# A graph layer's node update: eight groups to a loop pass, and groups visited by quarters

## The edit

The order of visits takes one group of each of four quarters of the nodes in turn (0, 24, 48, 72, 1, 25, ...; the last two groups come last). The register loads of the ranges fetch eight groups at a time, not four, and the loops of all four compute engines in the second part have eight groups to a pass (the loop of SyncE keeps four). Waits on counts of constants go up to match the added transfers and one added iota. The buffers stay four deep.

```diff
@@ -30,12 +30,12 @@
 UNITS = len(GROUP_OF)
-HALF = GROUPS // 2
+QUARTER = GROUPS // 4


 def turn_of(g):

-    return 2 * g if g < HALF else 2 * (g - HALF) + 1
+    return 4 * (g % QUARTER) + g // QUARTER if g < 4 * QUARTER else g

@@ -162,7 +162,7 @@
-                self.regs = [eng.alloc_register(f"{name}_range{i}") for i in range(8)]
+                self.regs = [eng.alloc_register(f"{name}_range{i}") for i in range(16)]
@@ -178,8 +178,8 @@
                     self.eng.reg_mov(count, 1)
-                self.eng.wait_ge(s_rng, 48)
-                self.eng.load(self.regs, ranges[0:1, 0:8])
+                self.eng.wait_ge(s_rng, 96)
+                self.eng.load(self.regs, ranges[0:1, 0:16])

@@ -192,15 +192,23 @@

+            def run(self, total, body):
+
+                def eighth(g, turn, use):
+                    self.turn = turn
+                    body(g, turn % 4, 2 * use + turn // 4)
+
+                run_steps(self.eng, total, 8, GROUPS, 8, eighth)
+
             def visit(self, g, slot, regular, more, before=None):

                 eng = self.eng
-                if slot == 0 and at_least(g, 1):
-
-                    n = 8 if below(g, GROUPS - 3) else 2 * (GROUPS - g)
+                if self.turn == 0 and at_least(g, 1):
+
+                    n = 16 if below(g, GROUPS - 7) else 2 * (GROUPS - g)
                     eng.load(self.regs[0:n], ranges[0:1, bass.ds(g * 2, n)])
-                lo = eng.snap(self.regs[2 * slot], min_val=0, max_val=ET - 2)
-                hi = eng.snap(self.regs[2 * slot + 1], min_val=2, max_val=ET)
+                lo = eng.snap(self.regs[2 * self.turn], min_val=0, max_val=ET - 2)
+                hi = eng.snap(self.regs[2 * self.turn + 1], min_val=2, max_val=ET)
                 if before is not None:
@@ -327,9 +335,12 @@
                 sp.wait_ge(s_rng, 16)
-                for h in range(2):
-                    sp.dma_start(ranges[:].rearrange("o (u h c) -> o u h c", h=2, c=2)[:, :, h, :],
-                                 rng_d[h * HALF:(h + 1) * HALF].rearrange("(o u) c -> o u c", o=1)).then_inc(s_rng, 16)
+                for h in range(4):
+                    sp.dma_start(ranges[:, 0:8 * QUARTER].rearrange("o (u h c) -> o u h c", h=4, c=2)[:, :, h, :],
+                                 rng_d[h * QUARTER:(h + 1) * QUARTER].rearrange("(o u) c -> o u c", o=1)
+                                 ).then_inc(s_rng, 16)
+                sp.dma_start(ranges[:, 8 * QUARTER:], rng_d[4 * QUARTER:].rearrange("(o g) c -> o (g c)", o=1)
+                             ).then_inc(s_rng, 16)
                 sp.dma_start(early_d, early_i[0:len(EARLY)]).then_inc(s_early, 16)
@@ -403,7 +414,10 @@
                 pool.iota(node_i, [[1, 4], [4, P]], base=0, channel_multiplier=0).then_inc(s_cst, 1)
-                pool.iota(minus_i[:], [[-W, HALF], [-HALF * W, 2]], base=0, channel_multiplier=0).then_inc(s_cst, 1)
+                pool.iota(minus_i[:, 0:4 * QUARTER], [[-W, QUARTER], [-QUARTER * W, 4]], base=0, channel_multiplier=0
+                          ).then_inc(s_cst, 1)
+                pool.iota(minus_i[:, 4 * QUARTER:], [[-W, GROUPS - 4 * QUARTER]], base=-4 * QUARTER * W,
+                          channel_multiplier=0).then_inc(s_cst, 1)
                 pool.memset(ident[:], 0.0).then_inc(s_cst, 1)
@@ -434,7 +448,7 @@
-                dve.wait_ge(s_cst, 5)
+                dve.wait_ge(s_cst, 6)
@@ -864,7 +878,7 @@
-                    sp.dma_start(out[2 * use + slot // 2 + HALF * (slot % 2)], out_o[:, slot, :]
+                    sp.dma_start(out[use + QUARTER * slot if below(g, 4 * QUARTER) else g], out_o[:, slot, :]
@@ -908,7 +922,7 @@
-                run_steps(pool, GROUPS, 4, GROUPS, 4, body)
+                tiles.run(GROUPS, body)
@@ -961,7 +975,7 @@
-                run_steps(dve, GROUPS + 4, 8, GROUPS, 4, body)
+                tiles.run(GROUPS + 4, body)
@@ -1012,7 +1026,7 @@
-                run_steps(act, GROUPS + 2, 4, GROUPS, 4, body)
+                tiles.run(GROUPS + 2, body)
@@ -1060,7 +1074,7 @@
-                run_steps(pe, GROUPS + 3, 8, GROUPS, 4, body)
+                tiles.run(GROUPS + 3, body)

             def sync(sp):
                 sync_1(sp)

```

More of the change, by code:

```diff
@@ L425, in gpsimd_1 @@
                     if s == 0:
-                        pool.wait_ge(s_cst, 6)
+                        pool.wait_ge(s_cst, 7)
                         pool.affine_select(out=ident[:], in_=ident[:], compare_op=ALU.not_equal, fill=1.0, base=0,
@@ L631, in scalar_1 @@
                 act.wait_ge(s_w, 16 * 11)
-                act.wait_ge(s_cst, 8)
+                act.wait_ge(s_cst, 9)
                 def root(s):
@@ L739, in tensor_1 @@
                 pe.wait_ge(s_w, 16 * 11)
-                pe.wait_ge(s_cst, 9)
+                pe.wait_ge(s_cst, 10)
                 def transposes_of_ends(s, slot):
```

## The computation

```
h = maximum(layernorm(x), 0)                                  # x: 50000 x 128
m = relu(relu([h[src], h[dst], edge_attr] @ Wm1 + bm1) @ Wm2 + bm2)   # 25000 edges
agg = segment_sum(m, dst, 50000)                              # dst sorted, denser at low numbers
u = relu([h, agg] @ Wu1 + bu1)
out = x + h + (u @ Wu2 + bu2)

# how the inputs are drawn
src = randint(0, 50000, 25000)
dst = min(int(50000 * uniform(25000) ** 2), 49999); both sorted by dst
```

## The kernel as it stood

| | |
|---|---|
| median of 3 runs | 764.22 us (764.07 to 764.25) |
| the profiled execution | 762.43 us, its span 760.7 us |
| busy over the span | PE 91%, DVE 82%, ACT 81%, POOL 70% |
| DVE in the second part: one-hots (L920), add of hu (L943), add of xh (L954) | 103.0 us for 185, 66.8 us for 98, 66.6 us for 98 |
| moved per group in the second part | hu in, xh in, result out, 256 KB each |

### Profiler output for the unedited kernel

How to read it: one execution, slowest core, us unless ns; L and a number is a source line. 1 busy time by engine, 2 the same in 40 slices (tenths; PEclk the granted TensorE clock), 3 DMA queues, 4 the chain that set the end, 5 groups by cost and what they waited for, 6 DMA issues and landing times.

```text
span 760.7 us, 16979 instructions
## 1 busy us (share of the span) xinstructions
PE 695.3 (91%) x2566; PEld 368.4 (48%) x2567; DVE 627.0 (82%) x2206; ACT 617.1 (81%) x1434; POOL 533.4 (70%) x740
## 2 busy tenths in 40 slices
PE   0399999999999999999998999998999999999987
PEld 0154454555555554545444444455465555555453
DVE  2787888888888887888777878874899999999886
ACT  0598888888888888888787888787888898888885
POOL 7777777777777777777777777743577675666563
PEclk9999999999999999999999999999999999999999
DMA  5798888898898988888887888864999999999998
GB/s 137 198 303 276 279 287 278 291 292 288 267 299 273 290 279 281 283 281 277 272 275 246 280 276 275 266 201 171 295 322 270 318 326 348 340 352 341 358 360 300
DMA packets 118762, 215.89 MB, mean 284 GB/s; under 512 B 18858, under 2 KB 20268, under 8 KB 118732
## 3 DMA queue, kind: packets, MB, share of 16 engines
q1 hardware_dynamic: 106188, 189.87, 74.2%
q0 software_dynamic: 12544, 25.72, 13.0%
HBM read 135.56 MB, written 79.96 MB: 283 GB/s over the span
## 4 chain that ended last, share of the span: by engine, by line
PE 44%; ACT 15%; DMA 15%; issue 13%; DVE 5%; ACTq 2%; POOL 2%; POOLq 1%; SPq 1%; DVEq 1%
DMA xg<-x_in,hu_i 12%; ACT zn L642 7%; PE bank L795 5%; PE bank L1022 5%; PE bank L770 5%; PE bank L774 5%; PE bank L1055 4%; PE bank L764 4%; PE bank L757 4%; PE bank L1023 4%; PE bank L776 4%; PE bank L787 3%; ACT m2t L671 2%; ACT dist L983 2%; ACT high L974 1%
## 5 line engine op out<-in xcount | busy, mean ns | idle before, releaser
L421 POOL DMA_INDIRECT xg<-x_in,hu_i x392 | 382.9, 977 | 119.8 <-DMA xg<-x_in,hu_i 104.6
L890 POOL TENSOR_TENSOR low<-msgs,high 128x128 fp32r<-128x128 f32 x259 | 132.2, 523 | 76.6 <-ACT high L974 73.2
L642 ACT ACTIVATE zn<-xn,shift,rstd 128x128 f32<-128x128 f32 x392 | 160.2, 482 | 1.9 <-DVE shift L549 1.9
L1022 PE MATMUL bank<-hot,low 128*128 128x512 f32 x259 | 135.7, 524 | 10.8 <-issue 4.4
L920 DVE TENSOR_SCALAR hot<-node,dst_f,minus_base 128x512 fp32r<-128x512 f32 x185 | 103.0, 596 | 11.1 <-issue 7.6
L764 PE MATMUL bank<-ht,w_uh 128*128 128x512 f32 x196 | 105.4, 620 | 5.0 <-ACT hu_last L663 3.2
L507 DVE BATCH_NORM_STATS2 bn<-xg 128x6 f32<-128x128 f32 x392 | 80.6, 278 | 33.8 <-DMA xg<-x_in,hu_i 33.7
L566 DVE TENSOR_SCALAR xg<-xg,rstd,shift 128x128 f32<-128x128 f32 x392 | 104.9, 362 | 1.8
L1023 PE MATMUL bank<-hot,high 128*128 128x512 f32 x259 | 103.2, 398 | 0.0
L1055 PE MATMUL bank<-u_t,w_out 128*128 128x512 f32 x196 | 100.5, 595 | 1.0 <-ACT u_t L1007 1.0
L498 DVE BATCH_NORM_STATS2 bn<-xn 128x6 f32<-128x128 f32 x392 | 94.2, 276 | 0.0
(11 more groups left out here) (89 smaller groups left out, 1078.5 us busy)
## 6 DMA issues: line engine op xcount, KB each, us to landing
xh_o<-x_t_in SPq DMA_DIRECT2D x98, 256.0 KB, 3.5
xh_scratch<-xh_o SPq DMA_DIRECT2D x98, 256.0 KB
hu_i<-hu_scratch SPq DMA_DIRECT2D x98, 256.0 KB, 4.4
xh_i<-xh_scratch SPq DMA_DIRECT2D x98, 256.0 KB, 4.5
out<-xh_o SPq DMA_DIRECT2D x98, 256.0 KB, 4.5
xn<-x_in SPq DMA_DIRECT2D x48, 512.0 KB, 5.4
hu_scratch<-xh_i SPq DMA_DIRECT2D x85, 256.0 KB
xg<-x_in,hu_i POOLq DMA_INDIRECT x392, 3.3
```

The lines of the kernel that those rows point to most:

```text
L421: pool.indirect_dma_start(xg[:, slot, t, :], None, x, bass.IndirectOffsetOnAxis(ap=ends_all[:, s, t:t + 1], axis=0), engine_sem=s_made).th ...
L642: ins = act.activation(zn[:, slot % 2, t - 8, :], xn[:, slot, t - 8, :], ACT.Relu, bias=shift[:, slot % 2, t:t + 1], scale=rstd[:, slot % ...
L890: return pool.tensor_tensor(low[:, at, :], msgs[:, k, :], high[:, at, :].bitcast(F32), ALU.subtract)
L1022: pe.matmul(to, low[:, at, :], hot[:, at, :], start=start, stop=False, skip_group_check=True)
```

## Forecast, written ahead of the run

The prediction took VectorE as closest to setting the second part's pace, with 14.1 us of loop idle time; about 4 us from halved loads and 4 to 5 from evening gave 764.2 - 8.2 = 756.0 us, range 750.5 to 762.5.

## Measured

New time over old: 1.0956, so slower.

The changed kernel takes 836.5 us (median; 831.99 to 840.32) against 764.14 us: 1.0956 times the time before, 95% interval 1.0926 to 1.0987. That is 72 us slower, where 756.0 us had been forecast.

A forecast was written before the change was run, and what follows sets the result against it.

The forecast's parts named there:

- strongest way to a slower kernel: Second part: twice-long passes add a 1 us fetch gap on a paced engine at 11 passes, evening gains nothing; 768 us, slower 0.11.
- the evening: Second part: quarters spread dense groups evenly over the stage, taking some 4 to 5 us more off VectorE's idle time.
- 4 us from the loads: Second part: range loads every eight groups halve the issue gaps ahead of VectorE's one-hots, about 4 of 7.5 us.
- the light end: Later loop stretch, 620 to 740 us: VectorE busy for 108.0 of 120 us; quarters would end its waiting.
- the dense start: Early in the loop, dense-half groups with the most further tiles: VectorE busy 77.85 of 80 us, crowded until quarters spread them.
- VectorE comes closest to setting the pace: Second part: VectorE is nearest to the pacing engine, though not everywhere; only its 14.1 us of loop idle time can go.
- VectorE's own work: Second part: the number of tiles does not change, so VectorE's 236.4 us stay.
- the added transfers, registers and iota: First part: registers, five small range transfers and the iota lie off the path, so no cost was counted.

## Afterwards

### Why the prediction was wrong

**The cause of the 72 us.** The changed kernel's loop on GpSimd has 286 instructions in a pass, the one before 145. Its first pass began after a wait of 1.33 us, as short as before. But ahead of each of the ten passes behind it, after the jump back, GpSimd stood still for 7.55 to 9.97 us (8.8 us in the mean) with nothing to wait for but its own code, and all other engines then waited for it. From 560 to 740 us the queue that brings instructions moved 33 packets (0.27 MB), in the kernel before none. With the very same loop moved 67 instructions along GpSimd's stream, by code that is jumped over, the kernel took 760.67 us, the longest such wait was 2.0 us, and the instruction queue again moved nothing in that stretch. Moved by 256 it took 835.49 us, with 35 packets there. So the cause is shown: the code of a pass lay so that it did not stay in instruction memory, and part of it was fetched again for each pass. Against the kernel before that was measured beside each, the changed kernel is 72.4 us slower and the one moved by 67 is 1.6 us faster, a difference of 73.9 us. GpSimd's waits for "issue" (time in which it waited for nothing that the profile shows) ahead of its passes differ by 89.4 - 17.4 = 72.0 us. That the two figures are so near is in part luck: with the shift by 256 the same waits sum to only 73.9 us at nearly the same loss, since there a part of each stop (2.79 us in one of them) falls one instruction later.

The Trainium skill, page Runtime: NRT & Kernel Launch, section Instruction fetch mechanics, states that instructions are refilled in blocks of 256, that most engines hold two such blocks (512 instructions) and TensorE more, and that a taken branch to code outside them must wait for a fetch. The traces agree: the stops stand behind the jumps back only, a shift by about 256 kept them and one by 67 took them away, and a loop of 145 instructions, which can touch two blocks at most, never stopped. By that page, a loop of 286 touches three blocks when it begins in the last 29 places of one (an estimate, 256 x 2 - 286 + 1 = 227 being the first bad place; with the 262 instructions of the compiled loop only the last 5). By the same page three blocks of 16 KiB on each of the seven returns from 560 to 740 us would be 0.34 MB, an estimate; the queue moved 0.27 MB, so less than three whole blocks a return. At which place in a block the loop begins is in no trace, and it was not read there.

**The step that failed.** The prediction named this very mechanism as its strongest way to a slower kernel, "a fetch gap at each of 11 passes", but left it out of its sum, took it at 1 us each, for 768 us in all, and gave slower a chance of 0.11. The size was wrong: the gap is 8.8 us, at ten returns. Nor did the 768 us follow from its own terms: with no gain from the evening, 4 us from the loads and 11 us of gaps, 764.2 - 4 + 11 = 771 us. Nothing in the profile of before could size the gap: GpSimd's longest wait at the head of a pass was 1.4 us there and held a register load, and that kernel's loop had no stop for code at all. And it was thought of "on a paced engine". GpSimd has the most idle time of the four (25.83 us busy of 40 in the mean of the kernel before, from 540 to 740 us), but TensorE needs its low part for every tile, and GpSimd runs hardly ahead of it: of one stop of 9.65 us TensorE stood idle for 8.34 us, so that only 1.3 us were hidden.

**The evening of the load.** The prediction took 4 to 5 us from the order by quarters. With that order alone the kernel took 764.76 us against 762.24 us, 1.0032 times (1.0017 to 1.0047). VectorE's work was indeed spread evener (36.8 to 38.2 us busy in each 40 us, where it had been 34.7 to 39.8), but its idle time from 540 to 740 us stayed at 14.5 us (14.1 before). The step that failed is that idle time at the light end would be filled by work brought from the dense start: by bringing it, the dense start, which had run at 39.84 us of 40, took on idle time itself. Why an even mixture keeps VectorE waiting about 7% of the time was not isolated; ahead of its one-hots it waited 8.5 us for "issue" and 5.4 us for TensorE there, 7.6 and 3.4 us before. Nor is the premise shown that VectorE comes closest to setting the pace: TensorE was busy for 191.5 of the same 200 us and VectorE for 185.9, though TensorE's records may hold waits (in the kernel before a product with the low part took 0.79 us in one place and 0.40 us in another).

**The halved loads.** The prediction took 4 us from half as many range loads. Loops and loads of eight alone, in the old order and with 64 instructions skipped ahead of GpSimd's loop, so that it had no stop, took 759.67 us against 762.24 us, a gain of 2.6 us (ratio 0.9956 to 0.9985). So a small gain is there, but not where it had been worked out from: the issue waits ahead of VectorE's one-hots went only from 7.6 to 7.1 us between 540 and 740 us. A load of 16 registers takes 1,469 ns on VectorE in the median and one of 8 takes 716 ns, so half the number at twice the time saves nothing there. The waits that shrank are GpSimd's at the head of a pass, from 20.6 to 15.8 us, and ScalarE's for "issue" ahead of its high parts, from 12.6 to 7.1 us. Two runs of the order by quarters point to GpSimd as well: with eight groups to a pass on the three other engines and four on GpSimd the kernel took 1.0052 times the time before, with eight on GpSimd too, and no stop, 0.9984 times. That its loads alone make the gain is not shown.

**What held.** VectorE's own work did not change (626.1 us busy over the span, 627.0 before), and the added transfers, registers and iota did not show: GpSimd's first low part of the second part began at 523.1 us, and at 523.4 us before. Free of the stop, the whole change is worth 760.67 us against 762.24 us: 0.2% and not 1.1%.

**Is it GpSimd?** No. When ScalarE's loop of 325 instructions was moved by 190, with GpSimd's left where it has no stop, the kernel took 836.16 us. ScalarE waited for "issue" ahead of its high parts for 78.9 us in all, up to 7.0 us at a time, GpSimd ahead of its passes for 21.4 us, up to 2.4 us at a time. And with GpSimd's loop back at four groups and nothing skipped, the kernel took 764.74 us: the loops of eight on VectorE (299 instructions), ScalarE (325) and TensorE (344) brought no stop where they lay.

### What to carry to other kernels

Before a loop with a long body is unrolled further, count its instructions on every engine, the idle ones too. Here GpSimd's loop of 145 instructions never stopped, and for GpSimd's of 286 and ScalarE's of 325 the place decided: a shift by 67 instructions ahead of the loop took away a stop of up to 10 us a pass, and one by 190 brought one of up to 7 us, with a shorter one behind it. By the blocks that the Trainium skill states (page Runtime: NRT & Kernel Launch, section Instruction fetch mechanics) a loop of up to 256 instructions touches two at most wherever it lies, an estimate; no run here had a loop near that length. In a profile the sign is an idle time of several us near the head of each pass but the first, with "issue" as releaser, together with packets on the instruction queue in the midst of the loop, where there had been none. The test is a few dozen skipped instructions ahead of the loop. And an evener load is no gain by itself: ask whether the sum of the pacing engine's idle time falls.

### What the runs showed of the hardware

Behind a stop TensorE ran slower for a while. In the changed kernel it stood idle for 8.34 us up to 591.92 us. The windows before and after that (the columns are span, then busy time of PE, PEld, DVE, ACT and POOL, the granted clock, DMA share, GB/s):

```profile
576.00:581.00 5.00, 5.00 (x19) 3.41 (x19) 5.00 (x10) 4.89 (x14) 3.01 (x7) 1.00 1.02 386
592.00:596.00 4.00, 4.00 (x7) 2.09 (x8) 0.69 (x1) 4.00 (x11) 1.67 (x5) 0.50 0.28 93
```

The granted clock was 1.00 (2.4 GHz) before the idle time and 0.50 (1.2 GHz) in the 4 us behind it. TensorE's timeline shows what it did to the two products with Wu2, 1.91 us and not 1.02 us:

```profile
582.57 1.02 PE L1069 MATMUL bank<-u_t,w_out 128*128 128x512 f32 x2
591.92 0.79 PE L1036 MATMUL bank<-hot,low 128*128 128x512 f32 x1 [8.34 <-POOL low L904]
...
594.12 1.91 PE L1069 MATMUL bank<-u_t,w_out 128*128 128x512 f32 x2
```

Over the span the granted clock was 0.946, and 0.994 where GpSimd's loop had been moved by 67 instructions. How much of the loss is the clock's was not measured by itself.

A load of registers from SBUF grew with their number on all engines. From 8 registers (the kernel before) to 16 (loops and loads of eight alone) the median went from 716 to 1,469 ns on VectorE, from 571 to 1,142 ns on GpSimd, from 896 to 1,120 ns on ScalarE and from 1,164 to 1,611 ns on TensorE.
